# Expert results of a two-layer kernel: stored in unit order and gathered with addition, in place of scattered, collected and summed

## Chip, cores and metric

One core of one Trainium2 chip. The metric is device time in microseconds. The kernel before was timed in three runs: median 284.47 us, lowest 284.29, highest 285.22. The profile is of one further execution, recorded by the hardware profiler. Engines are called as in the profile: PE is TensorE's matmul, PEld its weight load, DVE is VectorE, ACT is ScalarE, POOL is GpSimd, SP is SyncE, which here only issues DMAs.

## The reference, cut to what matters

4096 tokens (16 sequences of 256) of 128 channels, fp32, pass two layers. Each layer is `x = x + s * silu(f)` on a normalized `xn`. The change is in the feed-forward part of layer 0, a mixture of eight experts with two chosen per token, beside a shared one:

```python
xn = _layernorm(x)
s = _L0_attn_ref(xn, ...)              # one-head attention in each sequence, 256 x 256
shared = (silu(xn @ shared_gate.T) * (xn @ shared_up.T)) @ shared_down.T
probs = sigmoid(xn @ router_w.T + routing_bias)
scores, indices = top_k(probs, 2)      # per token
scores = scores / sum(scores)
combined = sum over the two experts e of  w[t, e] * ((silu(xn @ gate_w[e]) * (xn @ up_w[e])) @ down_w[e])
x = x + s * silu(shared + combined)
# layer 1: attention by heads' weights, and a feed-forward whose expert is chosen per sequence
```

Layer 1 works by chunk in the same way: its statistics run over a sequence, its expert is the argmax of a small network on the last token of a sequence, and `x = x + s * silu(f)` is the output.

## The kernel before, in words

Each engine has one program, a list of steps in an order that is written out, and waits on semaphores; nothing overtakes on an engine. Tokens lie in 32 tiles of 128 (t), 8 chunks of four tiles (c), 16 sequences of two tiles (b).

The start: x is loaded by chunk, normalized (`stats0`, `norm0` on VectorE), turned (`turn_in`), and goes through the features of attention and router (`features`), and the shared FFN (`gate`, `up`, `down`). The shared FFN's rows end in `SH` (ScalarE, `down`, semaphore `s_sh`).

Routing: `best`, `second` and `positions` on VectorE find each token's two experts and its place in each expert's list, for chunks 0 to 2 first and then for 3 to 7. GpSimd's `disp` scatters each tile twice into a scratch `xs` in HBM, sorted by expert: rows of 130 words, the 128 channels, the address to which the result belongs (`slots`, from a loaded table `DI`), and the weight. `experts` builds a table of 71 units, each 128 rows of one expert, in an order in which the units 0 to 30 cover chunks 0 to 2, those up to 54 chunks 3 to 5, and the rest chunks 6 and 7 (`DONES`).

Attention of layer 0 follows, by sequence b: `scores`, `turn_m`, `mix` on TensorE; `scores` (with the maximum), `shift`, `inverse` on VectorE; exponential and `mix` on ScalarE. Units' silu steps wait until all 16 exponentials are done, as they use the same buffer.

Units (u = 0 to 70): SP's `fetch(u)` loads 128 rows of `xs` into `XS` (16 places); `turn_x` turns four of them, ScalarE copies; VectorE's `choose_w` copies the expert's weights to a fixed place; `gate_up` (L580), ScalarE's `gate` (silu, L1961), VectorE's `hidden` (L1317), `down_e` (L588), and ScalarE's `down_e` (L1968) writes the weighted result to `YS` (8 places, semaphore `s_ys`). GpSimd's `scat(u)` (L2435) scatters these rows by token to a scratch `yc`. A place of `YS`, and one of `XS` 16 units later, is free when the scatter has landed (semaphores `d_y`). When a set's scatters have landed, SP's `collect(c)` loads a chunk's results, two rows a token, 512 KB; VectorE's `add_results` (L1363) adds the two and `add_shared` (L1368) adds `SH`; ScalarE's `gated`, and VectorE's `gate_s` (L1373) and `gate_x` (L1378) finish layer 0 for the chunk.

Layer 1 by chunk begins among the units: `stats1`, `norm1`, `turn1`, `proj`, `squares`, `weigh`, `heads`, `center`, `soft`, `share`; GpSimd's `expand` (L2421) spreads the heads' shares over channels; `spread`, `dots`, `attention`, `attn_out` give the weighted heads; ScalarE's `weigh_out` (L2018) makes a copy of the output matrix scaled for each sequence, which `out1` multiplies. For three groups of sequences (chunks 0 to 2, 3 to 5, 6 and 7) `select` picks the experts, whereupon SP's `expert1(b)` loads weights and bias; GpSimd's `add_bias` (L2430) adds the bias to the residual; `ff_up`, `ff_out`, `gate1`, `end_s`, `end_x` and `store` end it.

Of the kernel before, what the change touches and what calls it, by code (L numbers as in the profile page):

```python
# [7 lines left out]
F32 = mybir.dt.float32  # L8
# [14 lines left out]
NOWHERE = 1 << 20  # L23
# [47 lines left out]
def program(nc, D, out):  # L71
    with ExitStack() as ctx:
# [3 lines left out]
        def sem(name):  # L76
# [15 lines left out]
        DI = sb("DI", [128, 64], I32)  # L92
# [8 lines left out]
        RW = sb("RW", [128, 8, 32])  # L101
        RB = sb("RB", [128, 512])
        HT = sb("HT", [128, 2, 128])
        POS = sb("POS", [128, 2, NT], I32)
        NI = sb("NI", [128, 2, 24], I32)
# [25 lines left out]
        ZB = YS[:, :, :].rearrange("p a b -> p (a b)")[:, 0:ROW]  # L131
# [9 lines left out]
        YC = xb_flat[:, 0:3072].rearrange("p (t s d) -> p t s d", s=2, d=128)  # L141
# [10 lines left out]
        WOB = EP[:, 1, :].rearrange("p (b d) -> p b d", d=128)  # L152
        N2, RN, DOT, SPI, HM, ATT = (SM[:, i, :] for i in range(6))

        xs = nc.dram_tensor("xs_scratch", [ROWS, ROW], F32, kind="Internal").ap()
        wf = nc.dram_tensor("wf_scratch", [NE, 128, 514], F32, kind="Internal").ap()
        bf = nc.dram_tensor("bf_scratch", [NE, 128], F32, kind="Internal").ap()
        yc = nc.dram_tensor("yc_scratch", [NB * 128 * 4, 128], F32, kind="Internal").ap()
# [3 lines left out]
        d_id, d_wa, d_c, d_di, d_fill, d_dist = (sem("d_" + n) for n in ("id", "wa", "c", "di", "fill", "dist"))  # L162
# [4 lines left out]
        d_yt = [sem(f"d_yt{c}") for c in range(8)]  # L167
# [5 lines left out]
        s_rows3 = sem("rows3")  # L173
# [12 lines left out]
        s_ya, s_acc, s_gs = sem("results_added"), sem("shared_added"), sem("end_gated")  # L186
# [6 lines left out]
        s_selx, s_soft, s_px, s_wob, s_h1, s_g1 = (sem(n) for n in (  # L193
            "sel_exp", "soft", "pi_spread", "wout_weighted", "h1", "end_silu"))
# [23 lines left out]
        def results(c, s):  # L218
            return YC[:, 4 * (c % 3):4 * (c % 3) + 4, s, :]

# [8 lines left out]
        def table(engine, row, u, top):  # L229

            return nc.values_load_multi_w_load_instructions(
                EI[row:row + 1, u:u + nu[u // 4]], engines=(engine,), min_val=0, max_val=top,
                skip_runtime_bounds_check_because="the unit table holds experts' offsets and rows of the scratch")[1]
# [9 lines left out]
        def _(e):  # L243
# [14 lines left out]
            e.dma_start(DI[:, :], D["dest"]).then_inc(d_di, 16)  # L258
            for c in range(5, 8):
                load_x(c)  # L260
            e.wait_ge(s_zero, 2)
            e.dma_start(xs[NE * STRIDE:ROWS, :].rearrange("(u p) r -> p u r", p=128),
                        ZB[:, :].unsqueeze(1).broadcast_to([128, SPARE, ROW])).then_inc(d_fill, 16)
# [6 lines left out]
            def fetch(u):  # L270
                g, j = divmod(u, 4)
                if u == 0:
                    e.wait_ge(s_experts, 1)
                    e.wait_ge(d_disp[0], 16 * 2 * NTS[0])
                if u == FULL:
                    e.wait_ge(d_fill, 16 * (NE + 1))
                    e.wait_ge(d_disp[1], 16 * 2 * NTS[1])
                if u >= 16:
                    e.wait_ge(p_xg, g - 3)
                    e.wait_ge(d_y[u % 8], 16 * ((u - 16) // 8 + 1))  # L280
                if j == 0:
                    row[g] = table(mybir.EngineType.SP, 1, u, ROWS - 128)
                e.dma_start(XS[:, g % 4, j, :], xs[bass.ds(row[g][j], 128), :]).then_inc(d_xs[g % 4], 16)

            def collect(c):
                if c in SETS:

                    last = DONES[set_of(c)]
                    for u in range(last - 8, last):
                        e.wait_ge(d_y[u % 8], 16 * (u // 8 + 1))  # L290
                if c >= 3:
                    e.wait_ge(s_ya, c - 2)
                e.dma_start(YC[:, 4 * (c % 3):4 * (c % 3) + 4, :, :].rearrange("p (b t) s d -> p b (t s d)", b=2),
                            yc.rearrange("(c b p q) d -> c p b (q d)", c=NC, b=2, q=4)[c]).then_inc(d_yt[c], 16)
# [55 lines left out]
            ends()  # L350
# [8 lines left out]
            fetch(14)  # L359
            fetch(15)  # L360
            fetch(16)
            fetch(17)
            fetch(18)
            fetch(19)
            fetch(20)
            fetch(21)
            fetch(22)
            fetch(23)
            fetch(24)
            fetch(25)  # L370
            store_b()
            fetch(26)
            fetch(27)
            load_w2()
            fetch(28)
            fetch(29)
# [3 lines left out]
            fetch(33)  # L380
            fetch(34)
            fetch(35)
            fetch(36)
# [3 lines left out]
            fetch(40)  # L387
            fetch(41)
            fetch(42)
            fetch(43)  # L390
            fetch(44)
            collect(0)
            fetch(45)
            fetch(46)
            collect(1)
            fetch(47)
            fetch(48)
            collect(2)
            fetch(49)
            fetch(50)  # L400
            fetch(51)
            fetch(52)
            fetch(53)
            fetch(54)
            fetch(55)
            fetch(56)
            fetch(57)
            fetch(58)
            fetch(59)
            fetch(60)  # L410
            fetch(61)
            fetch(62)
            fetch(63)
            fetch(64)
            fetch(65)
            fetch(66)
            fetch(67)
            fetch(68)
            collect(3)
            collect(4)  # L420
            collect(5)
            store_w2(0)
            fetch(69)
            fetch(70)
            store_w2(1)
            store_w2(2)
            store_w2(3)
            expert1(0)
            expert1(1)
            expert1(2)  # L430
            expert1(3)
            collect(6)
            collect(7)
# [3 lines left out]
            expert1(7)  # L437
            expert1(8)
            expert1(9)
            expert1(10)  # L440
            expert1(11)
            expert1(12)
            expert1(13)
            expert1(14)
            store(0)
            expert1(15)
            store(1)
            store(2)
# [8 lines left out]
        def _(e):  # L457
# [111 lines left out]
            def gate_up(u, k, free=None, n=0):  # L569
                g, j = divmod(u, 4)  # L570
                if u == 0:
                    e.wait_ge(s_experts, 1)
                    e.wait_ge(d_we, 16)
                if j == 0:
                    reg[g] = table(mybir.EngineType.PE, 0, u, 7 * 768)
# [8 lines left out]
            def down_e(u, k, free=None, n=0):  # L584
                e.wait_ge(s_hhe, u + 1)
                when(free, n)
                for f in range(2):
                    m = e.matmul(PS[k][:, 0:128], HHE[:, u % 3, f * 128:(f + 1) * 128],  # L588
                                 WE[:, bass.ds(reg[u // 4][u % 4] + (512 + f * 128), 128)], start=f == 0, stop=f == 1)
# [58 lines left out]
            def out1(c, k, free=None, n=0):  # L648
                e.wait_ge(s_wob, c + 1)
# [6 lines left out]
                for i in range(4):  # L656
                    m = e.matmul(PS[k][:, i * 128:(i + 1) * 128], tile(WT, 4 * c + i), WOB[:, (2 * c + i // 2) % 8, :],
# [41 lines left out]
            turn_in(0, 0)  # L699
            gate(0, 0)  # L700
            features(0, 6)
            gate(1, 2)
            features(1, 3)
            turn_in(1, 0, s_sg, 1)
            up(0, 5)
            features(2, 0)
            up(1, 1)
            features(3, 3, s_f, 2)
            turn_in(2, 2, s_sg, 2)
            turn_f(0, 4)  # L710
            gate(2, 7)
            features(4, 3, s_f, 4)
            features(5, 2)
            up(2, 6)
            gate(3, 0)
            gate(4, 5)
            turn_in(3, 1, s_hh, 2)
            up(3, 2)
            down(0, 4, s_ft, 1)
            features(6, 1)  # L720
            ranks(0, 7, s_sg, 3)
            gate(5, 3)
            up(4, 1, s_f, 7)
            gate(6, 5, s_sg, 5)
            gate(7, 0)
# [1893 lines left out]
```

## Time and profile before

| | us |
|---|---|
| median of the runs | 284.47 |
| the profiled execution | 285.03 |
| its span, first to last instruction | 283.2 |
| busy in the span: TensorE matmul | 267.6 |
| VectorE | 220.9 |
| ScalarE | 192.3 |
| GpSimd | 157.2 |

Busy time is the time in which an instruction of the engine ran; neighbours overlap a little, so the busy time of an engine is less than the sum of its instructions' durations. A window's row gives the stretch, its length, and the busy time of each engine with the number of its instructions; then the granted clock of TensorE as a share of full speed, the DMA engines' busy share, and GB/s. The chain of waits goes back from the last instruction to what released each one. A duration of a DMA from issue to landing includes its way through the queue.

### The profile page before, as it was taken

The numbers are of one execution on the slowest core, as the hardware profiler recorded it, in microseconds if no ns is written. First come the engines' busy times: TensorE is split into PE (matmuls) and PEld (weight loads), VectorE is DVE, ScalarE is ACT, GpSimd is POOL, SyncE is SP. The second block draws the span as 40 slices with busy tenths as digits, with TensorE's granted clock in tenths as the row PEclk, the third lists the DMA queues.
The fourth block names the chain that finished last, engine by engine and source line by source line (L and its number), as shares of the span: only waits on it lengthen the run. The fifth ranks groups of instructions, "written<-read, shape, count | busy, mean of one in ns | idle before, by whom it ended". The sixth has DMA issues, their size and how long they took to land.

```text
span 283.2 us, 6870 instructions
## 1 busy us (share of the span) xinstructions
PE 267.6 (94%) x1982; PEld 231.2 (82%) x1982; DVE 220.9 (78%) x828; ACT 192.3 (68%) x443; POOL 157.2 (56%) x175
## 2 busy tenths in 40 slices
PE   8899999999999999999899899999988989989993
PEld 6566877768898999999899798989887668758792
DVE  4998988996678767545455589858799999998996
ACT  2976764444555586465455476879979989979882
POOL 3101777777777777777677654774564853221140
PEclk9999999999999999999999999999999999999999
DMA  6997111114571111337433842336413857502823
GB/s 198 301 391 273 47 57 50 59 47 94 144 154 49 56 49 58 90 103 225 130 86 83 265 120 69 85 96 180 170 56 95 197 173 201 130 21 49 248 78 113
DMA packets 31222, 36.04 MB, mean 127 GB/s; under 512 B 4793, under 2 KB 24387, under 8 KB 30929
## 3 DMA queue, kind: packets, MB, share of 16 engines
q1 hardware_dynamic: 26864, 27.13, 34.0%
q0 software_dynamic: 4320, 8.47, 8.8%
q8 instruction: 17, 0.28, 0.4%
q14 instruction: 21, 0.16, 0.2%
HBM read 22.97 MB, written 14.12 MB: 131 GB/s over the span
## 4 chain that ended last, share of the span: by engine, by line
PE 61%; DVE 16%; DMA 9%; issue 6%; SPq 4%; ACT 1%; POOL 1%; DVEq 0%; POOLq 0%; ACTq 0%
PE PS L580 16%; PE PS L588 8%; PE PS L551 5%; PE PS L524 5%; PE PS L532 5%; PE PS L516 5%; PE PS L510 4%; DMA yc_scratch<-YS,XS 3%; PE PS L484 2%; DMA XS<-xs_scratch 2%; DVE XA L1100 2%; PE PS L566 2%; DMA DI<-in_dest 2%; PE PS L688 1%; DMA S<-wf_scratch 1%
## 5 line engine op out<-in xcount | busy, mean ns | idle before, releaser
L2435 POOL DMA_INDIRECT yc_scratch<-YS,XS x71 | 74.9, 1055 | 40.1 <-ACT YS L1968 26.3
L580 PE MATMUL PS<-XG,XT 128*128 128x128 f32 x568 | 72.1, 276 | 0.8 <-DVE HHE L1317 0.8
L580 PEld LDWEIGHTS PS<-XG,XT 128*128 128x128 f32 x568 | 67.4, 192 | 1.9 <-issue 1.6
L1317 DVE TENSOR_TENSOR HHE<-EP,PS 128x256 f32<-128x256 f32 x71 | 28.6, 414 | 25.2 <-ACT EP L1961 17.6
L2412 POOL DMA_INDIRECT xs_scratch<-XA,POS x32 | 31.8, 992 | 22.9 <-issue 22.9
L1961 ACT ACTIVATE EP<-PS 128x256 f32<-128x256 f32 x71 | 26.7, 388 | 24.9 <-PE PS L580 22.5
L588 PE MATMUL PS<-WE,HHE 128*128 x284 | 41.3, 279 | 0.8 <-DVE HHE L1317 0.6
L588 PEld LDWEIGHTS PS<-WE,HHE 128*128 128x128 f32 x284 | 36.3, 191 | 3.0 <-issue 2.7
L2412 POOL DMA_INDIRECT xs_scratch<-XB,POS x32 | 31.4, 981 | 9.8 <-issue 9.8
L1329 DVE COPY XT<-WE 128x512 f32 x71 | 30.0, 445 | 4.8 <-PE PS L580 4.4
L1968 ACT ACTIVATE YS<-PS,XS 128x128 f32<-128x128 f32 x71 | 25.3, 370 | 8.6 <-PE PS L588 8.0
L1100 DVE TENSOR_SCALAR XA<-X,MV,RS 128x128 f32<-128x128 f32 x64 | 19.1, 374 | 0.6
L2421 POOL COPY XT<-C 128x256 f32<-128x256 f32 x16 | 5.9, 399 | 24.2 <-DVE C L1438 24.1
L551 PE MATMUL PS<-F,EP 128*128 128x129 f32 x128 | 16.9, 277 | 0.6 <-ACT EP L1937 0.5
L551 PEld LDWEIGHTS PS<-F,EP 128*128 128x128 f32 x128 | 15.6, 191 | 1.8 <-ACT EP L1937 0.9
L510 PE MATMUL PS<-XT,WB 128*128 128x512 f32 x32 | 16.3, 602 | 0.7 <-ACT XT L1907 0.7
L524 PEld LDWEIGHTS PS<-WB,EP 128*128 128x128 f32 x128 | 15.2, 192 | 1.9 <-issue 1.2
L1089 DVE BATCH_NORM_STATS2 ST<-X 128x6 f32<-128x128 f32 x64 | 13.7, 275 | 3.6 <-DMA X<-in_x 3.6
L516 PE MATMUL PS<-XT,WB 128*128 128x512 f32 x32 | 16.2, 593 | 0.0
L532 PE MATMUL PS<-FT 128*128 128x256 f32 x64 | 16.2, 381 | 0.0
L1298 DVE CUSTOM_DVE_ANT_0 EP<-PS,C 128x256 f32<-128x256 f32 x32 | 12.2, 419 | 5.1 <-ACT EP L1937 3.6
L1937 ACT ACTIVATE EP<-EP 128x512 f32<-128x512 f32 x16 | 10.0, 629 | 8.9 <-DVE EP L1306 7.0
(222 smaller groups left out, 563.0 us busy)
## 6 DMA issues: line engine op xcount, KB each, us to landing
XS<-xs_scratch SPq DMA_DIRECT2D x71, 65.0 KB
XB<-yc_scratch SPq DMA_DIRECT2D x8, 512.0 KB, 4.6
WE<-in_we SPq DMA_DIRECT2D x1, 3072.0 KB, 14.5
X<-in_x SPq DMA_DIRECT2D x8, 256.0 KB, 5.0
out<-X SPq DMA_DIRECT2D x8, 256.0 KB, 2.7
S<-wf_scratch SPq DMA_DIRECT2D x7, 257.0 KB, 3.4
XB<-wf_scratch SPq DMA_DIRECT2D x6, 257.0 KB, 4.3
yc_scratch<-YS,XS POOLq DMA_INDIRECT x71, 2.6
```

The costliest lines, as they stand in the source:

```text
L510: e.matmul(PS[k][:, :], WB[:, f * 128:(f + 1) * 128], tile(XT, 4 * c, 4), start=True, stop=True).then_inc(p_g, 1)
L516: e.matmul(PS[k][:, :], WB[:, 256 + f * 128:256 + (f + 1) * 128], tile(XT, 4 * c, 4), start=True, stop=True).then_inc(p_u, 1)
L524: m = e.matmul(PS[k][:, t * 128:(t + 1) * 128], HHS[:, (2 * c + f) % 3, t * 128:(t + 1) * 128], WB[:, 512 + f * 128:512 + (f + 1) * 128], ...
L532: m = e.matmul(PS[k][:, i * 256:(i + 1) * 256], tile(FT, 2 * b + i), tile(FT, 2 * b, 2), start=True, stop=True)
L551: m = e.matmul(PS[k][:, i * 129:(i + 1) * 129], PT[:, kb, j, i * 128:(i + 1) * 128], F[:, 2 * b + j, 0:129], start=j == 0, stop=j == 1)
L580: m = e.matmul(PS[k][:, f * 128:(f + 1) * 128], WC[:, u % 4, f * 128:(f + 1) * 128], XG[:, g % 2, j * 128:(j + 1) * 128], start=True, stop ...
L588: m = e.matmul(PS[k][:, 0:128], HHE[:, u % 3, f * 128:(f + 1) * 128], WE[:, bass.ds(reg[u // 4][u % 4] + (512 + f * 128), 128)], start=f = ...
L1317: e.tensor_tensor(HHE[:, u % 3, :], SGE[:, u % 3, :], PS[k][:, 256:512], ALU.mult).then_inc(s_hhe, 1)
L1329: e.tensor_copy(WC[:, u % 4, :], WE[:, bass.ds(reg[u // 4][u % 4], 512)]).then_inc(s_wc, 1)
L1961: e.activation(SGE[:, u % 3, :], PS[k][:, 0:256], ACT.Silu, bias=0.0, scale=1.0).then_inc(s_sge, 1)
L2412: e.indirect_dma_start(out=xs, out_offset=bass.IndirectOffsetOnAxis(ap=POS[:, s, t:t + 1], axis=0), in_=T[:, t, :], in_offset=None, bounds ...
L2435: e.indirect_dma_start(out=yc, out_offset=bass.IndirectOffsetOnAxis(ap=XS[:, g % 4, j, 128:129].bitcast(U32), axis=0), in_=YS[:, u % 8, :] ...
```

## The change

What it does:

- `keep_y(u)` on SP stores a unit's 128 results to a scratch `ys` as they lie, 64 KB, waiting for `s_ys`. The 71 scatters, the address column and its table `DI` (`slots`), the eight collects and VectorE's 16 additions go. Rows of `xs` have 129 words.
- `results_places` on VectorE, after the first two `inverse` of the attention, works out where each token's two results lie in `ys`: for four blocks of 16 tiles by 40 table entries a comparison, a product and a sum.
- `gather(n)` on GpSimd, 64 of them: an indirect DMA for one tile and one of the two experts takes the tile's rows from `ys` and adds them onto `SH`. The second waits until the first has landed. `gated(c)` on ScalarE reads `SH` and waits for the gathers of its chunk.
- `expand` goes from GpSimd to ScalarE, and `add_bias` from GpSimd to VectorE. `weigh_out` goes: `attn_out` takes the sequence's scale itself, so `out1` multiplies the one matrix.
- `fetch(u)` from 16 on waits for `s_ys` and no longer for a landed scatter. The unit tables are loaded into registers eight entries at a time in place of four. ScalarE's first `down_e` waits for the fills from the zero rows.
- The orders of all engines' lists are written anew; `gated(0)` stands behind `gate(42)`, `gated(1)` behind `gate(48)`, `gated(2)` behind `gate(55)`, `gated(3)` behind `gate(61)`, `gated(4)` behind `gate(66)`, `gated(5)` behind `down_e(70)`. Some 700 lines of the diff are such moves and are left out.

```diff
@@ SP
             def fetch(u):
                 if u >= 16:
+                    e.wait_ge(s_ys, u - 15)
                     e.wait_ge(p_xg, g - 3)
-                    e.wait_ge(d_y[u % 8], 16 * ((u - 16) // 8 + 1))
...
+            def keep_y(u):
+                e.wait_ge(s_ys, u + 1)
+                e.dma_start(ys[128 * u:128 * u + 128, :], YS[:, u % 8, :]).then_inc(d_y[u % 8], 16)
...
             fetch(64)
+            keep_y(47)
+            keep_y(48)
             fetch(65)
@@ VectorE
+            def results_places():
+                offset, gain = past, kept
+                e.tensor_tensor(offset, cum, size, ALU.subtract).then_inc(s_vec, v.up())
+                e.wait_ge(s_vec, v.n)
+                e.tensor_tensor(offset, offset, first[:, 0:40], ALU.subtract).then_inc(s_vec, v.up())
+                e.wait_ge(s_vec, v.n)
+                e.tensor_tensor(gain[:, 8:40], offset[:, 8:40], offset[:, 0:32], ALU.subtract).then_inc(s_vec, v.up())
+                e.tensor_tensor(gain[:, 1:8], offset[:, 1:8], offset[:, 32:39], ALU.subtract).then_inc(s_vec, v.up())
+                e.tensor_copy(gain[:, 0:1], offset[:, 0:1]).then_inc(s_vec, v.up())
+                e.wait_ge(p_u, 2 * NC)
+                for h in range(4):
+                    P = RW[:, 5 + h // 2, 16 * (h % 2):16 * (h % 2) + 16]
+                    T = XT[:, 640 * (h % 2):640 * (h % 2) + 640].rearrange("p (t j) -> p t j", j=40)
+                    e.tensor_tensor(T, bc(P, [128, 16, 40]), first[:, 0:40].unsqueeze(1).broadcast_to([128, 16, 40]),
+                                    ALU.is_ge).then_inc(s_vec, v.up())
+                    e.wait_ge(s_vec, v.n)
+                    e.tensor_tensor(T, T, gain.unsqueeze(1).broadcast_to([128, 16, 40]), ALU.mult).then_inc(s_vec, v.up())
+                    e.wait_ge(s_vec, v.n)
+                    e.tensor_reduce(P2[:, h, :], T, AX, ALU.add).then_inc(s_vec, v.up())
+                e.wait_ge(s_vec, v.n)
+                e.tensor_tensor(POSY[:, :, :], RW[:, 5:7, :], P2[:, :, :].rearrange("p (s h) t -> p s (h t)", s=2),
+                                ALU.add).then_inc(s_found, 1)
...
-            def add_results(c):
...
-            def add_shared(c):
...
-                e.tensor_tensor(w, pi(k), w, ALU.mult).then_inc(s_ot, 1)
+                e.wait_ge(s_attn, b // 2 + 1)
+                e.scalar_tensor_tensor(out=w, in0=pi(k), scalar=ATT[:, b:b + 1], in1=w, op0=ALU.mult, op1=ALU.mult).then_inc(s_ot, 1)
@@ ScalarE
             def gated(c):
-                e.wait_ge(s_acc, c + 1)
-                e.activation(four(F, c), four(F, c), ACT.Silu, bias=0.0, scale=1.0).then_inc(s_gated, 1)
+                e.wait_ge(d_gb[c % 2], 64 * (c // 2 + 1))
+                e.wait_ge(p_mix, 2 * c + 2)
+                e.activation(four(F, c), SH[:, 4 * c:4 * c + 4, :], ACT.Silu, bias=0.0, scale=1.0).then_inc(s_gated, 1)
@@ GpSimd
-            def scat(u):
-                g, j = divmod(u, 4)
-                e.wait_ge(s_ys, u + 1)
-                e.indirect_dma_start(out=yc,
-                                     out_offset=bass.IndirectOffsetOnAxis(ap=XS[:, g % 4, j, 128:129].bitcast(U32), axis=0),
-                                     in_=YS[:, u % 8, :], in_offset=None, bounds_check=NB * 128 * 4 - 1,
-                                     oob_is_err=False).then_inc(d_y[u % 8], 16)
+            def gather(n):
+                c, s, i = n // 8, n // 4 % 2, n % 4
+                t = 4 * c + i
+                if n % 8 == 0:
+                    if c in SETS:
+                        last = DONES[set_of(c)]
+                        for u in range(last - 8, last):
+                            e.wait_ge(d_y[u % 8], 16 * (u // 8 + 1))
+                    e.wait_ge(s_sh, c + 1)
+                if n == 0:
+                    e.wait_ge(s_found, 1)
+                if s == 1:
+                    e.wait_ge(d_ga[i], 16 * (c + 1))
+                done = d_gb[c % 2] if s else d_ga[i]
+                e.indirect_dma_start(out=SH[:, t, :], out_offset=None, in_=ys[0:128 * DONES[set_of(c)], :],
+                                     in_offset=bass.IndirectOffsetOnAxis(ap=POSY[:, s, t:t + 1], axis=0),
+                                     compute_op=ALU.add).then_inc(done, 16)
```

## Rows read from the trace of the kernel before

**Rows 1.** The page: busy time of the engines, and the chain's shares.
```profile
PE 267.6 (94%) x1982; PEld 231.2 (82%) x1982; DVE 220.9 (78%) x828; ACT 192.3 (68%) x443; POOL 157.2 (56%) x175
...
PE 61%; DVE 16%; DMA 9%; issue 6%; SPq 4%; ACT 1%; POOL 1%; DVEq 0%; POOLq 0%; ACTq 0%
```

**Rows 2.** Busy time by stretch: PE, PEld, DVE, ACT, POOL, clock, DMA, GB/s.
```profile
61.00:103.70 42.70, 42.06 (x308) 38.04 (x307) 30.58 (x121) 23.90 (x55) 32.53 (x33) 1.00 0.34 90
103.70:220.80 117.10, 112.37 (x967) 107.54 (x967) 82.26 (x260) 79.62 (x209) 76.39 (x73) 1.00 0.41 120
220.80:235.00 14.20, 13.20 (x101) 9.68 (x93) 13.41 (x72) 13.19 (x37) 8.73 (x14) 1.00 0.65 184
235.00:259.30 24.30, 22.61 (x156) 18.17 (x155) 23.04 (x94) 22.32 (x53) 6.61 (x8) 1.00 0.34 89
259.30:283.20 23.90, 18.49 (x148) 16.95 (x146) 20.31 (x70) 16.33 (x36) 3.78 (x6) 0.99 0.48 144
```

**Rows 3.** Timeline, VectorE at 10 us (start, us, instruction, idle before).
```profile
10.19 0.26 DVE L1128 COPY XA<-DI 128x32 int32<-128x32 int32 x1 [0.47 <-DMA DI<-in_dest]
```

**Rows 4.** Groups of VectorE: count, busy us, mean ns, idle before.
```profile
L1445 DVE CUSTOM_DVE_ANT_1 F<-PS,F 128x256 f32<-128x256 f32 x16 | 6.6, 417 | 0.4 <-PE PS L645 0.4
...
L1363 DVE TENSOR_TENSOR F<-XB 128x512 f32<-128x512 f32 x8 | 5.4, 684 | 3.5 <-DMA XB<-yc_scratch 3.5
...
L1434 DVE TENSOR_REDUCE WA<-C 128x4 f32<-128x64 f32 x8 | 1.7, 211 | 0.0
...
L1168 DVE TENSOR_REDUCE RW<-XS 128x20 f32<-128x160 f32 x2 | 0.9, 432 | 0.1
L1164 DVE TENSOR_TENSOR XS<-XS,RW 128x160 f32<-128x160 f32 x2 | 0.7, 326 | 0.1
```

**Rows 5.** Timeline of POOL: the scatters of units 30, 54 and 60.
```profile
151.60 1.14 POOL L2435 DMA_INDIRECT yc_scratch<-YS,XS  x1 [0.78 <-ACT YS L1968]
...
190.94 0.97 POOL L2435 DMA_INDIRECT yc_scratch<-YS,XS  x1 [0.30 <-issue]
...
205.46 2.13 POOL L2435 DMA_INDIRECT yc_scratch<-YS,XS  x1 [1.94 <-ACT YS L1968]
```

**Rows 6.** Groups of POOL.
```profile
L2435 POOL DMA_INDIRECT yc_scratch<-YS,XS x71 | 74.9, 1055 | 40.1 <-ACT YS L1968 26.3 <-issue 13.8
...
L2430 POOL TENSOR_TENSOR XA<-XA,EP 128x512 f32<-128x512 f32 x8 | 9.8, 1236 | 8.4 <-DMA EP<-bf_scratch 7.1 <-PE PS L601 1.2
```

**Rows 7.** DMA issues: count, KB each, median us from issue to landing.
```profile
yc_scratch<-YS,XS POOLq DMA_INDIRECT x71, 2.6
...
xs_scratch<-YS SPq DMA_DIRECT2D x8, 65.0 KB, 2.8
```

**Rows 8.** The chain that ended last, among the units (start, us, what).
```profile
127.54 6.34 DMA yc_scratch<-YS,XS
135.21 2.19 DMA XS<-xs_scratch
...
156.93 4.54 DMA XS<-xs_scratch
```

**Rows 9.** Timeline of VectorE: hidden(69) and (70), then gate_s(6) and (7).
```profile
217.02 0.74 DVE L1317 TENSOR_TENSOR HHE<-EP,PS 128x256 f32<-128x256 f32 x2
...
238.11 1.28 DVE L1373 TENSOR_TENSOR F<-F,S 128x512 f32<-128x512 f32 x2
```

**Rows 10.** Timeline of ScalarE: the last unit's result.
```profile
223.73 0.41 ACT L1968 ACTIVATE YS<-PS,XS 128x128 f32<-128x128 f32 x1
```

**Rows 11.** Two lines of VectorE: durations min/median/max ns, first and last start.
```profile
L1378 DVE TENSOR_TENSOR X<-X,F x8: 652/682/1682, 170.3 to 239.9; 128x512 f32<-128x512 f32 x8
...
L1466 DVE SCALAR_TENSOR_TENSOR SM<-SM x8: 139/152/818, 229.7 to 275.3; 128x2 f32<-128x2 f32 x8
```

**Rows 12.** Groups of ScalarE.
```profile
L2018 ACT ACTIVATE EP<-WD,SM 128x128 f32<-128x128 f32 x16 | 5.5, 392 | 0.4 <-DVE SM L1471 0.4
...
L2011 ACT ACT_TABLE_LOAD x3 | 3.8, 1283 | 0.1
```

More of the change, by code:

```diff
@@ L1762, in _ @@
-            choose_w(66)
+            choose_w(64)
+            hidden(61, 4)
+            hidden(62, 3)
+            choose_w(65)
+            gate_s(3)
+            choose_w(66)
+            gate_x(3)
+            fuse_b(6)
+            hidden(63, 7)
+            weigh(1)
+            stats1(3)
             choose_w(67)
-            gate_x(3)
+            hidden(64, 2)
+            center(0, 1)
+            weigh(2)
             choose_w(68)
-            sel_logits(0, 3)
-            gate_s(4)
@@ L1768, in _ @@
-            stats1(3)
-            weigh(2)
-            hidden(64, 5)
-            hidden(65, 7)
+            choose_w(69)
+            hidden(65, 7)
+            hidden(66, 4)
+            sel_logits(0, 4)
+            center(1, 3)
+            gate_s(4)
+            choose_w(70)
+            gate_x(4)
+            select(0)
+            stats1(4)
+            hidden(67, 2)
+            norm1(3)
+            share(0)
+            hidden(68, 3)
+            hidden(69, 7)
+            hidden(70, 0)
@@ L1811, in _ @@
-            dots(5, 3)
-            select(1)
-            attn_out(5, 3)
-            add_results(6)
-            add_results(7)
-            add_shared(6)
-            add_shared(7)
-            ff_out(0, 0)
-            ff_out(1, 2)
-            gate_s(6)
+            dots(4, 3)
+            dots(5, 2)
+            weigh(5)
+            attention(2)
+            gate_s(6)
+            end_s(0, 1)
+            attn_out(4, 3)
+            end_x(0)
+            add_bias(2)
+            attn_out(5, 2)
@@ L1821, in _ @@
+            gate_x(6)
+            share(4)
+            stats1(6)
+            ff_out(1, 4)
+            dots(6, 5)
+            dots(7, 0)
+            add_bias(3)
+            attention(3)
+            ff_out(2, 7)
+            norm1(6)
+            attn_out(6, 5)
             gate_s(7)
-            gate_x(6)
+            attn_out(7, 0)
             gate_x(7)
-            stats1(6)
+            end_s(1, 3)
             stats1(7)
-            ff_out(2, 2)
-            norm1(6)
-            share(4)
+            end_x(1)
@@ L1829, in _ @@
+            add_bias(4)
             norm1(7)
[L1830 to L1847 removed]
@@ L1848, in _ @@
[L1848 to L1863 removed]
+            ff_out(3, 6)
+            add_bias(5)
+            dots(8, 7)
+            dots(9, 4)
+            center(5, 3)
@@ new lines, in _ @@
+            attention(4)
+            end_s(2, 2)
+            attn_out(8, 7)
+            weigh(6)
+            sel_logits(2, 1)
+            weigh(7)
+            attn_out(9, 4)
+            select(2)
+            center(6, 6)
+            share(5)
+            center(7, 6)
+            end_x(2)
+            share(6)
+            ff_out(4, 3)
+            dots(10, 2)
+            share(7)
+            dots(11, 3)
+            end_s(3, 0)
+            attention(5)
+            end_s(4, 5)
+            attn_out(10, 2)
@@ L1864, in _ @@
+            dots(12, 0)
+            attn_out(11, 3)
             end_x(3)
[L1865 to L1867 removed]
+            add_bias(6)
+            ff_out(5, 7)
+            dots(13, 2)
             end_x(4)
[L1869 to L1878 removed]
```

2132 lines of the change are left out of this document (1036 added, 1096 removed).

## The prediction

> **What bounds the kernel now.** I read the page first for shares, then the chain of waits, then the engines' busy time by stage, then the timelines of the places that the change touches. The page says TensorE: busy 94% of the span, and the chain that ended last runs over it for 61% [rows 1]. A mean over stages hides who is late where, so the windows matter more. The granted clock is 1.00 nearly throughout [rows 2], so nothing is to be won or lost there. The attention stage (61 to 103.7 us) has TensorE busy for 42.1 of 42.7 us and VectorE for 30.6. The units' stage (103.7 to 220.8) has TensorE busy for 112.4 of 117.1, so 4.7 us of visible idle. Behind it the picture turns: from 220.8 VectorE is busy for 13.4 of 14.2 us, then 23.0 of 24.3, then 20.3 of 23.9, and ScalarE 13.2, 22.3 and 16.3: the tail belongs to VectorE, with ScalarE close [rows 2]. So a saving counts in the units' stage if it feeds TensorE, and in the tail if it takes work from VectorE or brings chunk 7 sooner.
>
> **Part 1, the start.** The slots go: two copies and a load that VectorE waited 0.47 us for [rows 3]. They stood ahead of the first features, on the path while TensorE still lacks work. With two copies of about 0.2 us that is at most 0.9 us of VectorE; later TensorE is full, so I take -0.5.
>
> **Part 2, results_places, new on VectorE in the attention stage.** Its steps: eight two-input operations on 640 elements, four reductions of 640 to 16, and seven small ones, each waiting for the one before. For the two-input ones the rows give 326 ns at 160 elements and 684 at 512 [rows 4], a slope of 1.02 ns an element, so 0.81 us at 640: 6.5 us for eight. A reduction costs 211 ns at 64 elements and 432 at 160 [rows 4]. By that slope (2.3 ns) 640 cost 1.5 us, by the two-input slope 0.8; the first pair differs in layout as well, and the new view is contiguous like the 64-element one, so I take 0.8, 3.2 for four, with 6.0 as the upper end. The small ones at the 211 of the small row are 1.5. The sum is 11.2, with short hand-overs 11.5 (to 14.5). VectorE's stage goes from 30.6 to some 41.6 us (fuse_b's 0.5 leaves it) of 42.7. The cover is VectorE's idle time, 12.1 us, but that idle time was the slack in a chain that passes VectorE twice for every batch. TensorE's list has 4.4 us less in the stage (one down, two up, one gate, one gate_up fewer; one turn_f and one turn_x more), which helps. Bounds: 0 (all covered) and +11.5 (none); I take +2, nearer to the covered end because the idle row is there.
>
> **Part 3, the units' results.** Out go 71 scatters, each some 0.97 us of GpSimd, mean 1.055, and 0.30 (13.8 over 46) between them [rows 5, 6]. In come 71 stores on SP. The nearest row for one is SP's 65 KB write to scratch from the same YS, 2.8 us to landing, against 2.6 for a scatter [rows 7]. So a slot of YS comes free after a store and no longer after GpSimd's queue. XS rows are released by s_ys itself, without a scatter's landing. The chain shows what this removes: from 127.5 a scatter that lands in 6.3 us, then a fetch, then at 156.9 a fetch of 4.5 us beside the collects [rows 8]. The price: SP's queue is in order, so a fetch now stands behind stores that wait for results; the list puts a store of a unit some 18 earlier ahead of each fetch, about 20 us of lead, and I cost it at nothing (with that lead gone, a late unit would hold the next fetch for its 2.2 us of landing). VectorE loses six chunks' additions before the last unit, 12 x 0.68 = 8.2 us [rows 4], where it was full with chunks 3 to 5. Of the 4.7 us of idle TensorE I take back 3.0 (bounds 0 and 4.7). Against it TensorE's list carries 1.6 us more between the first and last down_e (one gate_up, two spreads, heads and fuse_b more, a turn_x fewer). Net -1.4.
>
> **So the last hidden** ends at 217.8 before [rows 9] and at 217.8 - 0.5 + 2.0 - 1.4 = 217.9 after. The two halves cancel.
>
> **Part 4, the gathers.** No row shows a gather or an adding DMA. Nearest is the scatter with its 128 rows of 512 bytes: 0.97 + 0.30 = 1.27 us of GpSimd's time. The lower end is 1.0 (no gap), the upper 2.4 (the longest scatter, 2.13, with its gap [rows 5]). I take 1.27. A second-slot gather waits for the landing of the one four earlier, 5.1 us before; at the scatter's 2.6 [rows 7] that wait is free. Queued behind the waits are all later gathers, and ScalarE's gated(c), in the order of its list, waits for them with the units' silu steps behind it. Set 0: unit 30's scatter was issued at 151.6 [rows 5], so its store lands by about 154 and chunk 0 is ready 8 gathers and a landing later, 167, when unit 42 is due; the list has gated(0) behind gate(42), chunks 1 and 2 six units apart or more. No stall at 1.27.
> Set 1: unit 54 at 190.9 [rows 5], plus 2.8, plus 24 x 1.27 = 224.2. Set 2: the last YS was written 6.3 us behind the last hidden (224.1 against 217.8) [rows 9, 10], so 224.2 after, stored 227.0. Then 15 x 1.27 + 2.6 = 21.7: chunk 7 complete at 248.7, and with a table load of 1.28 us [rows 12] and a silu of about 0.6 ready for gate_s(7) at 250.6. Before it came at 238.75 [rows 9]. This is the change's new late arrival: +11.9 us.
>
> **Part 5, the tail.** After the last hidden VectorE gets add_bias, 8 x 0.68 = 5.5, and loses four additions, 2.7: +2.8. GpSimd's additions, 1236 ns each [rows 6], go. VectorE stood still beside them: gate_x took 1.68 instead of 0.68 once, an attention step 0.82 instead of 0.15 [rows 11]. Those two rows alone give 1.7 back, the eight additions' whole time would give 9.8; I take 3.5, near the rows. VectorE's total is thus unchanged (-0.7). Between the last hidden and gate_s(7) before took 238.75 - 217.8 = 21.0 us. The list after has there four add_bias, three attentions, two each of dots, gate_x and stats1, and one each of attn_out, end_s, end_x, ff_out, gate_s and weigh more, four additions and a center fewer: 10.5 us by their groups (add_bias and all on 512 elements 0.68, dots 0.5 and more [rows 4]), 9.5 at the overlap of neighbours (two gate_s of 0.68 take 1.28, shorter steps overlap more [rows 9]; 0.9). So VectorE arrives at 217.9 + 30.5 = 248.4, 2.2 us ahead of the data. Behind gate_s(7) before took 283.2 - 238.75 = 44.4. The list after has there three attentions, two dots, and one each of attn_out, end_s, end_x, ff_out, gate_x, norm1, share, stats1 and weigh fewer, four add_bias more: -7.8, with the overlap -7.0, and 3.0 of the 3.5. That leaves 34.4: 250.6 + 34.4 = 285.0. ScalarE trades weigh_out (16 x 0.39 [rows 12]) for expand (16 of about the same), nothing; two more table loads, 15 for 13 by the order of the functions, 2.6 us [rows 12], lie in its idle time of 10.6 us in the tail. TensorE no longer waits for weighted copies of Wout; it isn't the bound there, so nothing.
> At one place the skill speaks against the change. The rows: beside VectorE's 64 weight copies the scatters took 0.97 to 2.13, mean 1.055 [rows 5, 6]. The Trainium skill, SBUF - State Buffer, section "SBUF: two separate sides", says that GpSimd can't write a DMA's descriptors while VectorE runs a two-port operation such as an fp32 copy, and its next section measures 3.1 us for such a DMA against 0.62 alone. An estimate by that section has set 1's gathers at 24 x 3.1 = 74 us, over 40 us later. The trace here shows less than a tenth of that effect, and the sum goes by the trace.
>
> **Sum.** Span 285.0 against 283.2: +1.8. The profiled execution took 285.03 with its 283.2 span, 0.56 above the median of 284.47; by it 286.8, by the median 286.3. I forecast 286.3.
>
> **Rivals.** (1) Faster: the attention stage covers results_places wholly and TensorE's 4.7 us of idle time all go. The last hidden is then at 217.8 - 0.5 + 0 - 3.1 = 214.2, chunk 7 at 246.9, the end at 281.3, or 282.6; with gathers at the lower end VectorE decides, 214.2 + 30.5 + 34.4 = 279.1, or 280.4. Say 281.5. It decides if batches are reordered so that VectorE's idle time was real slack; for it speaks that TensorE has less to do there, against it that VectorE would be busy for 97%. (2) A gather costs more than a scatter, by the adding or by the port that VectorE's copies hold. It decides from 1.27 on, where the data already come last. At 1.5 set 1 ends 24 x 0.23 = 5.5 later, 2.8 of it slack, and set 2 adds 15 x 0.23 = 3.5: 6.2 more, 292.5. (3) results_places is not covered at all: 9.5 more, 295.8. (4) The change doesn't free the fetches, since SP's queue is now held by stores: the 3.0 of part 3 stay, 289.3.
>
> **How the numbers follow.** Forecast 0.42, rival 1 0.33, rival 2 0.13, rival 3 0.07, rival 4 0.05. A measurement tells 0.3% (0.85 us) from no change, so 283.6 to 285.3 is the same. Faster: rival 1 and 0.05 of the forecast, 0.38. Same: 0.15, nearly all of it the forecast's lower part. Slower: the forecast's rest 0.22 and rivals 2 to 4, 0.47. The forecast's own range is 283 to 289; with bounds and rivals 279 (rival 1 with more of GpSimd's 9.8 us given back) to 296 (rival 3). About 0.08 lies below and 0.1 above.
>
> **What would show it.** Last hidden at 218 (part 2: scores to first hidden 2 us longer; part 3: TensorE idle under 2 us between). Gathers every 1.27 us; POOL waits for no landing; ScalarE does not wait for a gather in the units' stage. gate_s(7) near 250 with VectorE idle for about 2 us before it. No VectorE step of twice its median in the tail. Wrong if results_places takes far from 11.5 us, if a gather's period is above 1.4, or if the units end outside 214 to 222.

## The result and the profile after

The changed kernel takes 320.92 us (median of 10 runs, 319.13 to 322.35) against 285.22 us beside it: 1.1236 times the kernel before, 95% interval 1.1194 to 1.1279. Ratios and intervals, here and below, compare runs of the chip's faster state taken beside each other, so they are not exactly the quotient of the two medians. The forecast was 286.3 us, with a range up to 296. The time went up, as forecast, but the forecast was for 1.8 us, with a chance of 0.47 that it would be slower at all: the sign says little for the reasoning, and the size was off by more than 34 us.

The page of the changed kernel: the engines, the queue that GpSimd's DMAs go through (packets, MB, share of 16 engines), the chain that ended last by engine, and the group of the gathers (count, busy us, mean ns of one, idle before).

```profile
PE 279.3 (87%) x1982; PEld 240.9 (75%) x1982; DVE 222.8 (70%) x836; ACT 197.9 (62%) x447; POOL 168.4 (53%) x143
...
q0 software_dynamic: 11264, 8.43, 15.2%
...
PE 49%; POOL 22%; DVE 10%; issue 8%; DMA 7%; ACT 2%; SPq 1%; POOLq 1%; DVEq 0%; ACTq 0%
...
L2494 POOL DMA_INDIRECT SH<-ys_scratch,POSY x64 | 101.2, 1582 | 64.7 <-DMA ys_scratch<-YS 45.8
```

Against [rows 1], GpSimd's share of the chain has gone from 1% to 22%, and TensorE's busy share of the span from 94% to 87%. GpSimd as a whole is busy only 53% of the span, so the average over stages hides it. The waits (who, for whom, total us, times, longest) and then GpSimd's timeline (start, us, instruction, idle before) show where it sits:

```profile
ACT F L2037 <- DMA SH<-ys_scratch,POSY: 29.3, 8, 6.9
DVE F L1434 <- ACT F L2037: 27.0, 7, 6.9
...
PE PS L633 <- DVE HHE L1388: 5.8, 1, 5.8
...
PE PS L594 <- DVE RW L1369: 5.6, 1, 5.6
```

```profile
157.90 1.59 POOL L2494 DMA_INDIRECT SH<-ys_scratch,POSY  x1 [44.20 <-DMA ys_scratch<-YS]
...
201.76 1.54 POOL L2494 DMA_INDIRECT SH<-ys_scratch,POSY  x1 [0.30 <-issue]
203.61 1.54 POOL L2494 DMA_INDIRECT SH<-ys_scratch,POSY  x1 [0.30 <-issue]
...
246.50 1.54 POOL L2494 DMA_INDIRECT SH<-ys_scratch,POSY  x1 [0.30 <-issue]
249.65 1.54 POOL L2494 DMA_INDIRECT SH<-ys_scratch,POSY  x1 [1.61 <-DMA ys_scratch<-YS]
...
278.11 1.54 POOL L2494 DMA_INDIRECT SH<-ys_scratch,POSY  x1 [0.30 <-issue]
```

These six are the first gather of the kernel, the last and the first at each of the two borders between sets, and the last of all. A gather takes 1.54 us with 0.30 behind it, a period of 1.85, where a scatter took 0.97 with 0.30 [rows 5]. From 157.90 to 279.65 GpSimd issues all 64 with one pause of 1.61 us (the group's other idle time is the wait for the first and 62 gaps of 0.30): set 1 waits not for its results but for set 0's gathers, and set 2 for set 1's but for that pause. The end can be added up along it: start 157.90, then 101.2 us of gathers (a few are longer than 1.54), 18.9 of gaps, 1.6 of the pause, 3.0 to gated(7), and 36.6 behind that make 319.2, of a span of 319.3. ScalarE stands in front of gated, in the order of its list, with the units' silu steps behind it; its timeline at chunks 1 and 7, and then VectorE's and TensorE's behind chunk 1:

```profile
190.18 0.63 ACT L2037 ACTIVATE F<-SH 128x512 f32<-128x512 f32 x1 [6.89 <-DMA SH<-ys_scratch,POSY]
...
282.68 0.63 ACT L2037 ACTIVATE F<-SH 128x512 f32<-128x512 f32 x1 [5.16 <-DMA SH<-ys_scratch,POSY]
```

```profile
190.84 0.69 DVE L1434 TENSOR_TENSOR F<-F,S 128x512 f32<-128x512 f32 x1 [6.88 <-ACT F L2037]
191.45 0.87 DVE L1388 TENSOR_TENSOR HHE<-EP,PS 128x256 f32<-128x256 f32 x2
```

```profile
192.47 2.05 PE L633 MATMUL PS<-XG,XT 128*128 128x128 f32 x8 [5.76 <-DVE HHE L1388]
```

At chunk 1 ScalarE stood 6.89 us, with units still to come. VectorE stood as long in its own list, in front of gate_s(1) (L1434), which needs this gated and has the next hidden (L1388) behind it, and TensorE 5.76 us for that hidden. So a late gather holds the units by two lists. Of the 29.3 us of waits at gated, 19.9 lie before the last hidden (chunks 0 to 4). The stage windows (columns as in [rows 2]) show what follows for TensorE:

```profile
70.00:83.00 13.00, 7.44 (x54) 6.84 (x53) 12.62 (x31) 4.72 (x11) 10.26 (x10) 0.92 0.55 140
83.00:105.00 22.00, 22.00 (x143) 20.10 (x142) 15.84 (x65) 12.44 (x31) 16.52 (x18) 0.89 0.18 55
105.00:155.00 50.00, 49.81 (x437) 49.03 (x436) 27.97 (x78) 28.81 (x81) 6.86 (x7) 1.00 0.39 108
...
187.00:200.00 13.00, 7.53 (x48) 7.56 (x49) 6.99 (x22) 5.01 (x15) 10.87 (x8) 0.74 0.55 95
200.00:235.00 35.00, 31.55 (x256) 27.59 (x254) 18.80 (x71) 23.41 (x61) 29.51 (x19) 1.00 0.51 93
235.00:247.00 12.00, 7.90 (x47) 7.07 (x48) 8.35 (x37) 10.70 (x27) 9.87 (x8) 0.72 0.58 115
```

Until 155 the units run with TensorE full. Behind the first gather there are stretches in which all of TensorE, VectorE and ScalarE are little busy (187 to 200: 7.5, 7.0 and 5.0 of 13 us) while GpSimd is busy for 10.9. The last hidden is over at 245.2, where before it was over at 217.8 [rows 9].

A second loss lies earlier, from 70 to 83 us, where TensorE is busy for 7.44 us of 13. VectorE's timeline and TensorE's in that place:

```profile
70.81 0.18 DVE L1334 TENSOR_TENSOR RB<-RB 128x40 f32<-128x40 f32 x1
...
71.51 0.81 DVE L1345 TENSOR_TENSOR XT<-RW,RB 128x640 f32<-128x640 f32 x1
...
73.22 0.82 DVE L1350 TENSOR_REDUCE P<-XT 128x16 f32<-128x640 f32 x1
...
81.41 0.22 DVE L1352 TENSOR_TENSOR POSY<-RW,P 128x64 int32<-128x64 f32 x1
```

```profile
73.57 1.03 PE L584 MATMUL PS<-FT 128*128 128x256 f32 x4
...
75.76 1.06 PE L603 MATMUL PS<-F,EP 128*128 128x129 f32 x8
82.38 0.69 PE L594 MATMUL PS<-C,RW 128*128 128x128 f32 x2 [5.56 <-DVE RW L1369]
82.86 1.92 PE L584 MATMUL PS<-FT 128*128 128x256 f32 x4
```

results_places runs from 70.81 to 81.63, 10.8 us in one piece. The scores of the next batch stand behind it in VectorE's list, TensorE runs dry for 5.56 us, and when it starts again the same four matmuls take 1.92 us where they took 1.03: the mean granted clock of 83 to 105 is 0.89, so part of that stretch ran at 1.2 GHz (from 82.38 to 88.13 it is 0.53). The five groups of matmuls up to 88.1 us take 2.9 us longer than such groups take at the full clock. The first hidden comes at 109.54 instead of 103.0.

### The profile page after: what moved, and what is told of

It reads as the page before. It is cut to its first block, busy times and chain, and to the rows that moved or that the text cites. A ratio compares the mean times of both kernels' runs of the same rounds, so it can differ in the third digit from the quotient of the medians.

```text
span 319.3 us, 6808 instructions
## 1 busy us (share of the span) xinstructions
PE 279.3 (87%) x1982; PEld 240.9 (75%) x1982; DVE 222.8 (70%) x836; ACT 197.9 (62%) x447; POOL 168.4 (53%) x143
## 3 DMA queue, kind: packets, MB, share of 16 engines
q0 software_dynamic: 11264, 8.43, 15.2%
## 4 chain that ended last, share of the span: by engine, by line
PE 49%; POOL 22%; DVE 10%; issue 8%; DMA 7%; ACT 2%; SPq 1%; POOLq 1%; DVEq 0%; ACTq 0%
POOL SH L2494 22%; PE PS L633 11%; PE PS L641 6%; PE PS L576 4%; PE PS L568 4%; PE PS L562 4%; PE PS L584 4%; PE PS L603 4%; DMA SH<-ys_scratch,POSY 3%; PE PS L536 2%; PE PS L718 2%; DMA X<-in_x 2%; DMA ys_scratch<-YS 2%; PE PS L594 1%; PE PS L618 1%
## 5 line engine op out<-in xcount | busy, mean ns | idle before, releaser
L2494 POOL DMA_INDIRECT SH<-ys_scratch,POSY x64 | 101.2, 1582 | 64.7 <-DMA ys_scratch<-YS 45.8
L633 PE MATMUL PS<-XG,XT 128*128 128x128 f32 x568 | 75.4, 283 | 8.4 <-DVE HHE L1388 5.8
L633 PEld LDWEIGHTS PS<-XG,XT 128*128 128x128 f32 x568 | 70.2, 198 | 10.3 <-issue 10.2
L1388 DVE TENSOR_TENSOR HHE<-EP,PS 128x256 f32<-128x256 f32 x71 | 29.0, 416 | 30.0 <-ACT EP L2022 18.7
L641 PE MATMUL PS<-WE,HHE 128*128 x284 | 43.7, 288 | 3.4 <-ACT YS L2031 1.8
L641 PEld LDWEIGHTS PS<-WE,HHE 128*128 128x128 f32 x284 | 37.8, 199 | 6.5 <-issue 6.1
L1434 DVE TENSOR_TENSOR F<-F,S 128x512 f32<-128x512 f32 x8 | 5.5, 691 | 27.0 <-ACT F L2037 27.0
L2037 ACT ACTIVATE F<-SH 128x512 f32<-128x512 f32 x8 | 5.1, 632 | 29.3 <-DMA SH<-ys_scratch,POSY 29.3
L1152 DVE TENSOR_SCALAR XA<-X,MV,RS 128x128 f32<-128x128 f32 x64 | 18.2, 353 | 0.6
L584 PE MATMUL PS<-FT 128*128 128x256 f32 x64 | 17.6, 412 | 0.0
L2005 ACT ACTIVATE S<-PS,SU 128x128 f32<-128x128 f32 x32 | 9.8, 365 | 12.5 <-DVE SU L1382 12.3
```

The source lines that it names most:

```text
L584: m = e.matmul(PS[k][:, i * 256:(i + 1) * 256], tile(FT, 2 * b + i), tile(FT, 2 * b, 2), start=True, stop=True)
L633: m = e.matmul(PS[k][:, f * 128:(f + 1) * 128], WC[:, u % 4, f * 128:(f + 1) * 128], XG[:, g % 2, j * 128:(j + 1) * 128], start=True, stop ...
L1388: e.tensor_tensor(HHE[:, u % 3, :], SGE[:, u % 3, :], PS[k][:, 256:512], ALU.mult).then_inc(s_hhe, 1)
L2494: e.indirect_dma_start(out=SH[:, t, :], out_offset=None, in_=ys[0:128 * DONES[set_of(c)], :], in_offset=bass.IndirectOffsetOnAxis(ap=POSY[ ...
```

## The experiments

Theory 1: GpSimd's price for an adding gather makes one chain of all 64, and ScalarE's wait in front of gated starves the units. Theory 2: results_places, uncovered in the attention stage, delays all that follows. Within theory 1 the price could come from the addition, from the direction, or from VectorE's copies.

### What a gather costs, by itself

```
for t in range(12): scatter(t)                 # out=yc, out_offset
for t in range(12): gather(t, G, add=False)    # in_=ys, in_offset
for t in range(12): gather(t, H, add=True)     # compute_op=ALU.add
...
```

> A small kernel of its own, which computes nothing of the reference: on GpSimd, one after the other, 12 scatters of 128 rows of 512 bytes, 12 plain gathers and 12 adding gathers of the same shape with VectorE idle, then 12 plain and 12 adding gathers with 60 VectorE copies (fp32, 128x512) beside each dozen. Theory A (the addition makes the gather dear): scatter and plain gather take about 0.97 us of GpSimd with 0.30 between, as scatters do in the kernel before, and the adding gather the 1.54 with 0.30 of the changed kernel, in both surroundings. Theory B (the direction does): the plain gather takes 1.54 too. Theory C (VectorE's copies do): all three take about 0.97 quiet, and the dozens beside the copies 1.5 and more.

One row of each dozen from GpSimd's timeline: scatter, plain gather, adding gather; then plain and adding beside the copies.

```profile
42.95 0.97 POOL L67 DMA_INDIRECT yc_scratch<-X,IX  x1 [0.30 <-issue]
...
61.91 0.95 POOL L72 DMA_INDIRECT G<-ys_scratch,IX  x1 [0.30 <-issue]
...
83.88 1.54 POOL L72 DMA_INDIRECT H<-ys_scratch,IX  x1 [0.30 <-issue]
...
101.70 1.09 POOL L72 DMA_INDIRECT G<-ys_scratch,IX  x1 [0.31 <-issue]
...
122.88 1.82 POOL L72 DMA_INDIRECT H<-ys_scratch,IX  x1 [0.30 <-issue]
```

Theory A holds: the direction costs nothing, the addition 0.59 us. Copies of VectorE without a break (60 in some 21 us) add 0.14 to a plain gather and 0.28 to an adding one. Theory A had left that out, but it isn't what makes the changed kernel's gathers dear: their median is 1.54, the quiet price.

### Plain gathers in the kernel

```
-                                     in_offset=...(ap=POSY[:, s, t:t + 1], axis=0),
-                                     compute_op=ALU.add).then_inc(done, 16)
+                                     in_offset=...(ap=POSY[:, s, t:t + 1], axis=0)).then_inc(done, 16)
```

> The changed kernel with plain gathers: the addition is left out, everything else stays. Theory A (the addition makes a gather dear): the period falls from 1.85 to about 1.27 us, 64 x 0.58 = 37 us of GpSimd's chain go, the units no longer wait for it, the last hidden comes near 225 instead of 244.8, and the time falls to about 293. Theory B or C (direction or VectorE's copies): the period stays near 1.85 and the time near 321.

Measured 291.57 us, 1.0256 (1.0225 to 1.0287) times the kernel before: 29.4 us below the changed kernel. The queue and the group on that kernel's page:

```profile
q0 software_dynamic: 4096, 8.43, 10.4%
...
L2494 POOL DMA_INDIRECT SH<-ys_scratch,POSY x64 | 63.0, 984 | 73.5 <-DMA ys_scratch<-YS 54.9
```

The mean falls from 1582 to 984 ns and ScalarE's waits at gated from 29.3 to 4.4 us. The packets fall from 11264 to 4096, with the same bytes: 128 plain transfers at 32 packets, so an adding gather makes (11264 - 64 x 32) / 64 = 144.

### One gather a chunk, and half of them

```
@@ ScalarE, gated(c)
-                e.wait_ge(d_gb[c % 2], 64 * (c // 2 + 1))
+                e.wait_ge(d_gb[c], 16)      # the second kernel: 64
...
@@ GpSimd, gather(n)
-                if s == 1:
-                    e.wait_ge(d_ga[i], 16 * (c + 1))
-                done = d_gb[c % 2] if s else d_ga[i]
+                if n % 8 >= 1:      # the second kernel: >= 4
+                    return
+                done = d_gb[c]
...
```

> The changed kernel with one gather of the eight in each chunk (the other results are left out of the sum); it still waits for its set's stored results, and ScalarE for it. Theory 1 (the gathers' price on GpSimd is the main loss: one chain from the first gather to the last): gated no longer waits in the units' stage, the last hidden comes near 224, its chunk 7 is complete near 239, VectorE decides the tail, about 288 in all. Rival (the new order of the lists, SP's stores or results_places cost the time, and the gathers only fill it): over 310.

> The changed kernel with the first-slot gathers alone (32 adding gathers of the 64; the second-slot results are left out). If GpSimd's chain costs only what reaches past the rest of the kernel, half of it costs next to nothing: set 2's eight gathers begin near 229 and land by 246, and gated(7) stood ready at 250.25 with one gather a chunk: about 289. If each gather costs its share wherever it stands, half of the 32.6 us between one gather a chunk and all: about 303.

Measured 288.34 us (1.0136, 1.0103 to 1.0168) with 8 gathers, and 288.58 (1.0143, 1.0107 to 1.0180) with 32. With 8, gated waits for nothing; from the timelines of that kernel, the last three hidden on VectorE and gated(7) on ScalarE:

```profile
221.54 1.08 DVE L1388 TENSOR_TENSOR HHE<-EP,PS 128x256 f32<-128x256 f32 x3 [0.15 <-ACT EP L2022]
```

```profile
250.25 0.63 ACT L2037 ACTIVATE F<-SH 128x512 f32<-128x512 f32 x1
```

The last hidden is over at 222.6, 22.6 us sooner than in the changed kernel, and from there to the end it takes 63.7 us for 74.1: some two thirds of what the other 56 gathers cost is lost in the units, the rest in the tail.

So 8, 32 and 64 adding gathers take 288.3, 288.6 and 320.9 us. The cost isn't a share per gather: it begins where the chain of GpSimd reaches past the rest. With 32, set 2 begins at 227.8 after 12.5 us in which GpSimd waited for the last stores, and gated(7) at 250.76 waits for nothing.

### Without results_places

```
-                offset, gain = past, kept
-                ...
+                e.tensor_scalar(POSY[:, :, :], c_("unit")..., 0.2, None, ALU.mult).then_inc(s_found, 1)
```

> The changed kernel without results_places: one VectorE operation fills the rows with a constant pattern, so other rows are gathered than the tokens' own; the 64 adding gathers stay. Theory 2 (results_places lies uncovered in the attention stage, and everything behind it, the first gather too, starts later by that): first hidden 6 to 7 us sooner (103 instead of 109.5), first gather likewise, the time 6 to 8 us less, about 314. Rival (it is covered, or the gathers' chain takes up what it gives back): within 2 us of 321.

This kernel gathers other rows than the tokens' own, as many and in the same way. Measured 313.99 us (1.1050, 1.1016 to 1.1084), 6.9 less: theory 2 holds. The first hidden comes at 100.68, 8.9 us sooner (5.56 of TensorE's idle time and the 2.9 at the lower clock make 8.4 of it), the first gather at 149.23, and in the window from 70 to 83 (columns as above) TensorE is full:

```profile
70.00:83.00 13.00, 13.00 (x96) 12.13 (x96) 8.06 (x34) 8.24 (x19) 9.69 (x10) 1.00 0.56 137
```

### Neither

> The changed kernel with one gather a chunk and without results_places (both left out as before). If the two causes are separate and in series: 288.3 less 6.9, about 281.5, so 3 us below the kernel before, which is then what the new order and SP's stores are worth. Rival (without the gathers' chain the tail takes up a later start): 286 to 288.

Measured 281.89 us, 0.9852 (0.9778 to 0.9927). The two causes are separate and in series: 288.34 - 281.89 = 6.45, as 320.92 - 313.99 = 6.93. What is left of the change (the order of the lists, SP's stores, the steps that went), with one gather a chunk, is worth about 2.7 us against the median of 284.56 beside it; the interval of the ratio allows 2 to 6. No kernel that computes everything could keep all of it, as 56 gathers and results_places are left out. The profiled executions say where it lies: the first hidden comes 2.1 us sooner (100.90 for 103.0), the units take 0.7 us longer, and from the last hidden (over at 216.33) to the end of the span at 280.0 it takes 63.7 us for 65.4. VectorE's timeline, the last three hidden:

```profile
215.25 1.08 DVE L1369 TENSOR_TENSOR HHE<-EP,PS 128x256 f32<-128x256 f32 x3 [0.15 <-ACT EP L2003]
```

### results_places among the units

```
-            results_places()
+            places = results_places()     # a generator: one step at each next()
             ...
             hidden(3, 7)
+            next(places)
             ...                           # so on to hidden(18)
```

> The changed kernel, everything computed, with the steps of results_places taken out of the attention stage and put one by one behind hidden(3) to hidden(18). If its place is what costs (no slack in the attention stage), the time falls as without it, to 314 or 315; if its 10.8 us of VectorE cost the same in the units' stage, it stays at 319 to 321.

Measured 314.25 us (1.0975, 1.0884 to 1.1065), 6.7 less, with everything computed. The place was the cost. The same 10.8 us of VectorE, one step behind each of 16 hidden, cost nothing that can be seen. But GpSimd's chain only begins sooner, and still runs without a gap from set 0 into set 1 (GpSimd's timeline, the gathers 1, 24 and 25):

```profile
151.30 1.60 POOL L2522 DMA_INDIRECT SH<-ys_scratch,POSY  x1 [37.79 <-DMA ys_scratch<-YS]
...
194.95 1.58 POOL L2522 DMA_INDIRECT SH<-ys_scratch,POSY  x1 [0.30 <-issue]
196.84 1.54 POOL L2522 DMA_INDIRECT SH<-ys_scratch,POSY  x1 [0.30 <-issue]
```

### Toward a version that beats both

Plain gathers, with the steps of results_places moved, and the addition left out:

> Plain gathers (the addition left out) and the steps of results_places moved behind hidden(3) to hidden(18): the least that a version with 64 gathers on GpSimd can take, as the additions cost nothing here. From 291.6, less the 6.7 that the move gave: 285. If the move gives less without the adding gathers' chain (VectorE's steps then delay units that are no longer waited for elsewhere): 287 to 290.

Measured 284.43 us, 0.9969 (0.9921 to 1.0016): no measurable difference from the kernel before. With these lists that is the least that 64 plain gathers took. With the additions done by VectorE it computes everything:

```
+            def add_results(c):      # twice: slot 0, slot 1
+                e.tensor_tensor(four(SH, c), four(SH, c), YC[:, ..., s, :], ALU.add).then_inc(s_ya, 1)
```

> All computed: results_places moved as above, plain gathers into chunk buffers, and VectorE adds them onto the shared rows (two 128x512 additions a chunk, 16 x 0.68 us). From the plain gathers' 291.6: less 6 for the place, plus 1.4 for chunk 7's additions behind the last landing and up to 1.4 for chunk 6's: 286 to 289. If VectorE's additions in the units' stage starve TensorE, over 291.

> All computed: as the version with plain gathers and VectorE's additions, with gated(0) to gated(4), gate_s, gate_x and stats1 of these chunks one unit later in their lists, and the additions of chunks 5 to 7 earlier in VectorE's. In the version before it ScalarE waited 17.2 us at gated for VectorE's additions. If these waits held the units: last hidden near 219 instead of 226.4 and about 290. If the additions' own time on VectorE is what the units lack: 297 to 301.

Measured 300.64 us (1.0492, 1.0413 to 1.0570) and 296.32 us (1.0419, 1.0338 to 1.0501). My 286 to 289 for the first missed, and the rival named there (VectorE's additions starve the units, over 291) came. I had counted only the additions of chunks 6 and 7. ScalarE's row in the waits of the first and of the second:

```profile
ACT F L2084 <- DVE SH L1451: 17.2, 8, 3.0
```

```profile
ACT F L2084 <- DVE SH L1451: 7.1, 6, 2.1
```

The second kernel takes away 10.1 us of these waits and gains 4.3 by the medians (the intervals of the two ratios overlap). These waits didn't hold the units: the last hidden is over at 226.8 in both, and the gain lies behind it. In the version without additions it is over at 217.6: 9.2 us sooner, about the 8.9 that six chunks' additions take on VectorE (1.48 each). That they delay the units step by step fits, but VectorE is busy only 70% there, and no run separates its place in the list from its time. No version that computes everything beat the kernel before.

## Why the prediction was wrong, step by step

**What bounds the kernel, and parts 1 and 3** (start, units' results). Last hidden without results_places was to be 217.8 - 0.5 - 1.4 = 215.9. With neither cause the last hidden was over at 216.3. The sum holds, its split doesn't, and that is luck: the gain is ahead of the first hidden (2.1), and the units themselves gained nothing (0.7 longer) where I had -1.4. There TensorE's extra work came as forecast (1.7 us more busy, for 1.6), but of its idle time between first and last hidden only 1.0 of 4.1 us went, where I took back 3.0. The start's 0.5 wasn't isolated.

**Part 2, results_places.** Its 11.5 us on VectorE were right: 10.8, and a step on 640 elements took 0.81 to 0.82, the reductions too. "I take +2" failed: it cost 6.9. I had named the danger, that VectorE's idle time was slack in a chain which passes it twice a batch, and then counted this idle time as cover because its row is there. A sum of idle time over a stage says nothing of one block of 10.8 us in a chain that comes to VectorE twice for each of 16 batches in 42.7 us. Spread in pieces of 0.8, the same work was covered. The step also left out the clock: from 1.00 before I had read that nothing was to be lost there, and TensorE, once dry, came back at a granted 0.53 (four matmuls in 1.92 us for 1.03).

**Part 4, the gathers.** This is the step that failed most. "I take 1.27" was right for a plain gather (1.25) and wrong for an adding one (1.85): the addition was priced at nothing, with 2.4 as the upper bound. "No stall at 1.27" fell with it: ScalarE stood 19.9 us at gated before the last hidden, which came 27 us later than forecast. Two of the three signs that I had named for being wrong came, a period above 1.4 and units that end outside 214 to 222. Replacing terms comes near the measured times: 286.3 + 4.9 for part 2 is 291.2, and plain gathers took 291.57. That the two agree so closely is partly luck: with plain gathers gated still waited 4.4 us and the last hidden came 1.8 later than this sum has it, and set 2's gathers began 4.7 us behind it where I had 9.1. The addition makes the other 29.4.

**Rivals.** Rival 2 named the mechanism, with a chance of 0.13. By its own reckoning the price of 1.85 gives 24 x 0.58 - 2.8 + 15 x 0.58 = 19.8, so 306.1, still far short. It left out that set 0's gathers could run into set 1's: in the changed kernel set 1 begins at 203.61 instead of the forecast 193.7 (9.9, of which set 0's later start is part). With 1.6 for set 2's wait and 2.0 for a last landing of 4.6 us instead of 2.6, that makes 319.6. (Two more terms nearly cancel: the table load of 1.28 us that I had put behind the landing was over before it, and the tail behind gate_s(7) took 1.6 longer.) Nor did my range hold the bounds I had set myself: at 2.4 us a gather the same reckoning gives 24 x 1.13 - 2.8 + 15 x 1.13 = 41 us more, some 327.6, and the range ended at 296. Rival 3 asked 9.5 for results_places, and 6.9 came. Rival 4's price came in part, since some two thirds of the 3.0 us of idle time stayed, but not by its cause: with neither cause TensorE waited for a fetch once, 1.3 us, where before it waited twice, 2.1 in all. Rival 1 would have needed both causes away, and 281.89 with neither meets its 281.5 by chance: the last hidden was over at 216.3, not at its 214.2.

**Part 5, the tail.** VectorE's path from the last hidden to the end was forecast as 30.5 + 34.4 = 64.9, and took 63.7 in the kernel with neither cause. From gate_s(7) at 283.35 to the end the changed kernel took 36.0 for 34.4. It missed little, and gate_x's long step of 1.68 us [rows 11] was gone with GpSimd's additions (0.69 at most).

**The port.** I had set the rule of the Trainium skill (SBUF - State Buffer) on VectorE's two-port operations and GpSimd's descriptors aside, by the scatters' rows. Its section "Who interferes with whom" says the two lock each other out of a shared port pair. The runs show the effect, 1.54 to 1.82 beside copies without a break, less for each gather than one copy's 0.36 us, and not the cause here: with VectorE working beside them as it does in the changed kernel, half of its gathers took 1.54 or less.

## What to carry to other kernels

Price a DMA for what it does and not for its bytes: an option on the same transfer (here the addition, 0.59 us on 0.95) can add more than half its issue time, and a short measurement of one instruction settles it. A chain on an engine that is half idle on average costs little until it reaches past the rest (3.2 us for 64 plain gathers in place of 8 adding ones), and then most of its length (38.2 us more of gathers on GpSimd cost 29.4): count its instructions from the earliest start to the latest need, across stages, and take the upper bound of an unmeasured price into the range. Slack is what lies between two links of a chain, not the idle time of a stage: put side work there in pieces no longer than the links allow.

## What the runs showed of the hardware that I had not expected

An indirect gather of 128 rows of 512 bytes holds GpSimd for 0.95 us plain and 1.54 us with the addition, and makes 32 packets against 144. TensorE came back from 5.56 us of idle time with the same four 128x256 matmuls at 1.92 us instead of 1.03, and from 5.76 us with eight 128x128 ones at 2.05 instead of 1.06; in two windows in which gated starved it the mean granted clock was 0.74 and 0.72. In the first place the lower clock cost some 2.9 us on top of the 5.56 of idle time.
